# A two-layer graph network kernel: the second edge stage written out with two buffers of relu rows, the node and feed stages written out, gates ahead of the message

## The diff under test

The second edge stage runs all its steps as straight code. Relu rows have two buffers used by turns (the second one lies in the weights of layer 0, which are no longer needed), and so have the factors. Relu of the next step's rows is cut into three parts put behind fixed units (in the first step it stays in one), and the scaling of the vector parts is done tile by tile. On VectorE the chain of the factors starts in the second tile of a step and not in the third, with the statistics of the relu rows put between the tile's operations, and the row statistics of the step after next begin in the fourth tile of a step. The node and feed stages run as straight code with the same work. In layer 0 ScalarE scales the gates of unit B before the message of unit A where it did so after it.

```diff
-            for k in range(-1, 3):
-                step(k, k, 0)
-            with run.Fori(0, LOOPS) as i:
-                for b in range(XB):
-                    step(i * XB + (3 + b), 3 + b, i)
-            for k in range(FULL, S + 1):
+            for k in range(-1, S + 1):
                 step(k, k, 0)
...
-            rows, u = sb("rows", [P, K, D]), sb("u", [P, K, D])
+            rows = sb("rows", [P, K, D])
+            spare = w["t_l0"][:, 0:K * D].rearrange("p (k c) -> p k c", k=K)
+            u_of = (lambda own: lambda g: (own, spare)[g % 2])(sb("u", [P, K, D])[:])
-            r, tmp = sb("r", [P, 2, K]), sb("tmp", [P, 2, K])
+            r, tmp = sb("r", [P, 2, 2, K]), sb("tmp", [P, 2, K])
...
+            if layer == 1:
+                for g in range(STEPS + DEPTH - 1):
+                    body(groups(g, 0), units_before(g), kinds_at(g), g < STEPS - 1, first(g + 1))
+                return
...
-                def relu(g):
+                def relu(g, of):
                     act.wait_ge(negm_ready, g + 1)
-                    act.wait_ge(ns_ready, 2 * g)
-                    act.wait_ge(nv_ready, K * g)
-                    for k in range(K):
-                        nc.scalar.activation(u[:, k], rows[:, k], ACT.Relu, bias=negm[:, k:k + 1]).then_inc(u_ready, 1)
+                    if g >= 2:
+                        act.wait_ge(ns_ready, 2 * (g - 1))
+                        act.wait_ge(nv_ready, K * (g - 1))
+                    for k in of:
+                        nc.scalar.activation(u_of(g)[:, k], rows[:, k], ACT.Relu, bias=negm[:, k:k + 1]).then_inc(u_ready, 1)
...
+                RELU_AT = {"BA": {("A", 0): range(0, 3), ("B", 1): range(3, 6), ("A", 1): range(6, K)}, "A": {("A", 0): range(0, K)}}
+                VECTORS_AT = {"BA": {("B", 0): (1,), ("A", 1): (2,), ("B", 2): (3,)}, "A": {("A", 0): (2, 3)}}
...
-                        after(at[kind], j, kind, at)
                         if layer == 0 and "B" in kinds and kind == kinds[-1]:
-                            scaled_gates(at["B"], j)
-                        if layer == 1 and "A" in kinds and kind == "A":
-                            if j == 0:
-                                vectors(at["A"], 1)
-                            if norm and j == 1:
-                                relu(at["N"])
-                            if norm and j == 3:
+                            if kind == "B":
+                                after(at[kind], j, kind, at)
+                                scaled_gates(at["B"], j)
+                            else:
+                                scaled_gates(at["B"], j)
+                                after(at[kind], j, kind, at)
+                        else:
+                            after(at[kind], j, kind, at)
+                        if layer == 1 and "A" in kinds:
+                            for n in VECTORS_AT[kinds].get((kind, j), ()):
+                                vectors(at["A"], n)
+                            if norm and (kind, j) in RELU_AT[kinds]:
+                                relu(at["N"], RELU_AT[kinds][kind, j])
+                            if norm and (kind, j) == ("A", EG - 1):
                                 vectors(at["N"], 0)
...
-                    dve.wait_ge(nv_ready, K * g)
-                    yield from rsqrt(nc, t, r[:], e, tmp[:], r_ready)
-                    yield
+                    if g >= 2:
+                        dve.wait_ge(nv_ready, K * (g - 1))
+                    yield from rsqrt(nc, t, r[:, g % 2], e, tmp[:], r_ready)
                     yield
...
+                def second_edges(t):
+                    pieces = row_stats(t, 1)
+                    def body(at, base, kinds, norm, ahead):
+                        nonlocal pieces
+                        for j in range(EG):
+                            if norm and j == 1:
+                                straight(pieces)
+                                pieces = row_factors(t, at["N"])
+                            if norm and j == EG - 1 and at["N"] + 1 < STEPS:
+                                if kinds == "A":
+                                    straight(pieces)
+                                rest = row_stats(t, at["N"] + 1)
+                                for k in range(K // 2):
+                                    next(rest)
+                                pieces = chain(pieces, rest)
+                            tile(t, at, j, kinds, lambda: next(pieces, None))
+                        if not norm:
+                            straight(pieces)
+                    return body
```

More of the change, by code:

```diff
@@ L17 @@
 from contextlib import ExitStack
-from itertools import zip_longest
+from itertools import chain, zip_longest
 import numpy as np
@@ L425, in nodes @@
         xs, x1s, gs = grp(io["x"]), grp(io["x1"]), grp(io["g"])
-        LOOPS = (S - 5) // XB
-        FULL = 3 + XB * LOOPS
         def steps(run, step):
-            for k in range(-1, 3):
-                step(k, k, 0)
-            with run.Fori(0, LOOPS) as i:
-                for b in range(XB):
-                    step(i * XB + (3 + b), 3 + b, i)
-            for k in range(FULL, S + 1):
+            for k in range(-1, S + 1):
                 step(k, k, 0)
@@ L576, in step @@
                 def step(k, at, i):
[L577 to L580, removed]
+                    t = Tick(dve, vec, 0, 0, before + sum(ticks(n) for n in range(-1, k)))
                     t.done()
@@ L1026, in scaled_gates, with vectors @@
                     nc.scalar.activation(val[:, j, GATEY:GATE], val[:, j, GATE:VS], ACT.Copy, scale=y_of(g, j)[:, 0:1]).then_inc(gates_ready, 1)
-                def relu(g):
+                def relu(g, of):
                     act.wait_ge(negm_ready, g + 1)
-                    act.wait_ge(ns_ready, 2 * g)
-                    act.wait_ge(nv_ready, K * g)
-                    for k in range(K):
-                        nc.scalar.activation(u[:, k], rows[:, k], ACT.Relu, bias=negm[:, k:k + 1]).then_inc(u_ready, 1)
-                def vectors(g, half):
-                    act.wait_ge(r_ready, g + 2)
[L1038 to L1043, removed]
+                    if g >= 2:
[3 more added lines that the diff above has]
+                        nc.scalar.activation(u_of(g)[:, k], rows[:, k], ACT.Relu, bias=negm[:, k:k + 1]).then_inc(u_ready, 1)
+                def vectors(g, j):
+                    act.wait_ge(r_ready, g + 2)
+                    act.wait_ge(tp_ready["A"], EG * g + j + 1)
+                    for s in range(2):
+                        k = 2 * j + s
+                        nc.scalar.activation(normed[:, j, s * D + C0:(s + 1) * D], u_of(g)[:, k, C0:D], ACT.Copy,
+                                             scale=r[:, g % 2, 1, k:k + 1]).then_inc(nv_ready, 1)
+                RELU_AT = {"BA": {("A", 0): range(0, 3), ("B", 1): range(3, 6), ("A", 1): range(6, K)}, "A": {("A", 0): range(0, K)}}
+                VECTORS_AT = {"BA": {("B", 0): (1,), ("A", 1): (2,), ("B", 2): (3,)}, "A": {("A", 0): (2, 3)}}
                 def body(at, base, kinds, norm, ahead):
@@ L1065, in _ @@
                 if layer == 1:
-                    relu(0)
+                    relu(0, range(K))
                     vectors(0, 0)
+                    vectors(0, 1)
                 move(0, 0, "A", 0, 0)
@@ L1231, in row_stats @@
                         n = t.mark(v.bn_stats(stats[:, 0, k], rows[:, k]))
-                    yield
+                        yield
                     t.wait(n)
@@ L1240, in row_factors @@
                         dve.wait_ge(u_ready, K * g + k + 1 + K)
-                        t.mark(v.bn_stats(stats[:, 1, k], u[:, k, 0:C0]))
-                        m = t.mark(v.bn_stats(stats[:, 2, k], u[:, k, C0:D]))
+                        t.mark(v.bn_stats(stats[:, 1, k], u_of(g)[:, k, 0:C0]))
+                        m = t.mark(v.bn_stats(stats[:, 2, k], u_of(g)[:, k, C0:D]))
                         yield
@@ L1275, in row_factors @@
                         v.tensor_tensor(normed[:, tiles, 0:2 * D].rearrange("p j (s c) -> p j s c", s=2)[:, :, :, 0:C0],
-                                        u[:, row, 0:C0].rearrange("p (j s) c -> p j s c", s=2),
-                                        r[:, 0, row].rearrange("p (j s) -> p j s", s=2).unsqueeze(3).to_broadcast([P, PAIR, 2, C0]),
+                                        u_of(g)[:, row, 0:C0].rearrange("p (j s) c -> p j s c", s=2),
+                                        r[:, g % 2, 0, row].rearrange("p (j s) -> p j s", s=2).unsqueeze(3).to_broadcast([P, PAIR, 2, C0]),
                                         ALU.mult).then_inc(ns_ready, 1)
@@ L1288, in norm_at, with first_edges @@
                     return layer == 1 and g < STEPS - 1
-                ahead_ticks = before + NORMS
                 def ticks_before(g):
-                    return ahead_ticks + sum(ticks(kinds_at(i), norm_at(i)) for i in range(g))
-                def body(at, base, kinds, norm, ahead):
```

(22 more changed lines are left out.)

## What the kernel has to compute

```python
# per edge: the rows of its two end nodes go through relu and the equivariant layer norm
s, v = _eq_ln(node_input, ln1_w0, ln1_b0, ln1_w1)
ms = src_s[edge_src] + dst_s[edge_dst]          # after one linear map each
mv = src_v[edge_src] + dst_v[edge_dst]
w = h @ rw3 + roff                              # radial weights of the edge
o0a = w1 * ms                                   # products with the edge direction Y1
o0b = w4 * (jnp.einsum('eud,ed->eu', mv, Y1) / SQ3)
o1a = (w2 * ms)[:, :, None] * Y1[:, None, :]
o1b = w3[:, :, None] * mv
o1c = w5[:, :, None] * (jnp.cross(mv, Y1[:, None, :]) / SQ2)
ls, lv = _eq_lin(ds, dv, lin_ws, lin_bs, lin_wv)   # values and attention logits
# softmax over the edges of a node, weighted sum into the node, projection,
# then a layer norm and the gated feed-forward part
```

## Baseline

| | |
|---|---|
| median of three runs | 3546.0 us (3539.87 to 3549.02) |
| profiled execution | 3532.82 us, span 3531.2 us |
| VectorE (DVE) busy | 3028.8 us, 86% |
| TensorE (PE) busy | 2545.0 us, 72% |
| ScalarE (ACT) busy | 2161.8 us, 61% |
| GpSimd (POOL) busy | 1536.8 us, 44% |
| DMA over the span | 372.49 MB, mean 105 GB/s |

### Its profile

The page is one execution under the profiler, slowest core; times in us unless marked ns, Lnnn a source line. Parts: engine busy times, 40 slices in busy tenths (PEclk is TensorE's granted clock), DMA queues, the critical chain, the costliest instruction groups (busy, mean ns, idle before and its releaser), DMA issues. The chain is left out here.

```text
span 3531.2 us, 86507 instructions
## 1 busy us (share of the span) xinstructions
PE 2545.0 (72%) x16926; PEld 2197.2 (62%) x16926; DVE 3028.8 (86%) x15269; ACT 2161.8 (61%) x6676; POOL 1536.8 (44%) x1308
## 2 busy tenths in 40 slices
PE   1000499999999588884776777777377569999998
PEld 0000499999999577763666666666266547777776
DVE  7889799999999888886998899988888778888886
ACT  3878566666666344443665566656144378888885
POOL 1434555555555188884444444443177601111111
PEclk9999999999999799996989899999688789999999
DMA  4777422222222055551111111111154466666663
GB/s 181 299 278 290 149 82 87 88 81 88 81 88 86 16 68 69 69 68 42 46 46 47 46 47 45 45 45 36 64 163 161 128 180 141 145 146 144 146 137 53
DMA packets 156441, 372.49 MB, mean 105 GB/s; under 512 B 42298, under 2 KB 85338, under 8 KB 145552
## 3 DMA queue, kind: packets, MB, share of 16 engines
q1 hardware_dynamic: 66640, 249.49, 20.3%
q0 software_dynamic: 89664, 121.73, 18.6%
HBM read 210.91 MB, written 167.15 MB: 107 GB/s over the span
## 5 line engine op out<-in xcount | busy, mean ns | idle before, releaser
L943 PE MATMUL e_tp<-weights_all,e_normed 128*128 128x128 f32 x1176 | 211.6, 292 | 519.2 <-DMA e_normed<-table_g,dst 372.4
L996 ACT COPY e_turned<-e_tp 128x384 f32<-128x384 f32 x980 | 466.7, 476 | 57.0 <-PE e_tp L943 56.1
L943 PEld LDWEIGHTS e_tp<-weights_all,e_normed 128*128 128x128 f32 x1176 | 154.1, 154 | 548.9 <-issue 413.8
L1514 POOL DMA_INDIRECT out<-a_rows,row x196 | 310.8, 1586 | 133.3 <-ACT a_rows L1590 108.3
L916 POOL DMA_INDIRECT e_rows<-out,src x196 | 199.1, 1016 | 380.6 <-ACT e_u L1033 325.6
L1771 POOL DMA_DIRECT2D out<-f_o x98 | 83.5, 852 | 626.2 <-DVE f_o L1826 617.2
L916 POOL DMA_INDIRECT e_normed<-table_g,src x196 | 203.5, 1038 | 305.2 <-PE e_tp L943 281.5
L1590 ACT COPY a_rows<-a_out 128x160 f32<-128x160 f32 x394 | 115.7, 294 | 343.0 <-DMA out<-a_rows,row 182.3
L1546 PE MATMUL a_out<-weights_l,a_turned 128*128 128x160 f32 x788 | 208.9, 350 | 126.6 <-ACT a_turned L1585 124.4
L955 PE MATMUL e_mm<-weights_l,e_turned 128*128 128x160 f32 x784 | 193.2, 330 | 123.9 <-ACT e_turned L996 122.2
L1122 DVE TENSOR_TENSOR e_parts_a<-e_mm,edge_y 128x288 f32<-128x288 f32 x392 | 179.1, 457 | 109.7 <-ACT e_msg L1005 71.1
(11 more groups left out here) (314 smaller groups left out, 9888.2 us busy)
## 6 DMA issues: line engine op xcount, KB each, us to landing
n_x<-in_x SPq DMA_DIRECT2D x28, 1120.0 KB, 7.7
out<-n_x SPq DMA_DIRECT2D x28, 1120.0 KB, 4.3
table_g<-n_g SPq DMA_DIRECT2D x28, 1120.0 KB, 4.9
table_agg<-e_fill SPq DMA_DIRECT2D x49, 640.0 KB
q_x<-out SPq DMA_DIRECT2D x49, 640.0 KB
f_x<-out SPq DMA_DIRECT2D x49, 640.0 KB, 3.9
f_agg<-table_agg SPq DMA_DIRECT2D x49, 640.0 KB, 5.4
out<-f_o POOLq DMA_DIRECT2D x98, 320.0 KB
```

The costliest lines, as they stand in the source:

```text
L943: last = nc.tensor.transpose(tp[:, slot, c * P:(c + 1) * P], src[:, c * P:(c + 1) * P], w["ident"])
L996: nc.scalar.copy(turned[:, KINDS.index(kind), j % RING], tp[:, slot, 0:3 * P]).then_inc(tp_moved, 1)
L1514: dma = nc.gpsimd.indirect_dma_start(table, to, rows[:, i % EG], None, bounds_check=bound, oob_is_err=False, compute_op=ALU.add)
```

## Measured

The edit saved 4.8% of the run time.

The changed kernel takes 3370.32 us, the median of four runs (3369.26 to 3374.2), the kernel before 3542.93 us (3533.22 to 3549.02). The ratio is 0.9517, 95% interval 0.9493 to 0.9541: 172.6 us less. The two profiled executions lie 162.8 us apart (spans of 3531.2 and 3368.4 us).

What follows compares the result with a forecast made beforehand. VectorE was taken to set the second edge stage's pace, and TensorE to nearly fill the first. Savings of 65 + 10 + 18 + 12 = 105 us took 3546 to 3441 us, with 3385 to 3495 in 8 of 10 cases.

Steps and rivals of the forecast that it cites:

- second edge stage, idle time of VectorE: Second edge stage: VectorE's 1.36 us idle per step, mostly waits for gathered rows and message copy, vanishes; 65 us less.
- first edge stage, gates ahead of the message: First edge stage: gates scaled in ScalarE's idle time bring the next turned copy earlier; 10 us less.
- feed loop: Feed stage: VectorE's stops at six loop starts, 17.1 us in all, go away; 18 us with the smaller ones.
- node loop: Node stage: stops of 11.8 and 10.0 us go away, though transfers may hide some; 12 us less.
- since TensorE has only 25 us to give, I take 10: First edge stage: TensorE, busy 755 of 780 us, limits the gain to 10 us, though weight loads wait 29.7 us.
- VectorE's work stays the same: Second edge stage: VectorE's busy time of 15.70 us per step is unchanged, so a step can go to about 15.7 us.
- The strongest way to slower: Second edge stage: fetching straight code stops 3.2 us in each of 48 steps, costing 154 us; kernel 3595 us.

## Looking back

### Why the prediction was right in direction and too small

The main cause of the measured gain is the swap in the first edge stage, with the loops of the node and feed stages and the new order of the second edge stage behind it. The swap lets ScalarE scale the gates before the message of the next unit and no longer between that message and the turned copy (its copy of three transposes, which TensorE's next matmuls read). With the swap alone in the kernel before, the time fell from 3543.91 to 3481.63 us, 62.3 of the 172.6 us. With the loops of the node, feed and second edge stages written out alone it fell by 65.3 us; between the traces the node stage lost 25.8 and the feed stage 29.3 us. The rest came with the new order and the second buffers of the second edge stage, 47 us shorter between the traces, of which writing out its loop alone gave about 2.

The forecast had four terms and was 68 us too small by the medians, 57 us by the traces; 51 us of that are the first edge stage, and the second edge stage, too large by 18 us, hid part of what the loops were short of. Forecast and measured between the traces, in us:

| term | forecast | measured |
|---|---|---|
| second edge stage, idle time of VectorE | 65 | 47 |
| first edge stage, gates ahead of the message | 10 | 61 |
| feed loop | 18 | 28 |
| node loop | 12 | 26 |
| sum | 105 | 162 |

Between the medians it is 172.6 us; the profiled execution before was 10 us faster than its median.

**The step that failed: "since TensorE has only 25 us to give, I take 10".** The mechanism of that paragraph was right: the gates stood between the message and the next turned copy, and TensorE's weight loads waited for that copy. The bound was wrong. It took TensorE's matmul busy time, 755 of 780 us, for the work that must be done. Durations of matmuls in the trace overlap, and their ends are modelled: in one tile 0.62 us lay between the start of three transposes and the next matmul where the changed kernel takes 0.33 us, yet the busy time showed a gap of 0.13 us only. With the gap closed the engine did 4632 matmuls where it had done 4254, in the same 580 us at the same granted clock of 1.00. The rows of the weight loads stood beside it the whole time. They were busy 698.64 of 780 us, so 81 us were free, and their wait ahead of that matmul stands in two rows, of which the forecast read one: 29.7 us put down to the turned copy, and 34.2 us before the same line put down to "issue". Together that is 63.9 us; both rows went with the swap, and the stage lost 61.4. One more run bears the mechanism out: with two idle copies of the gates' size put behind the message in the changed kernel, the stage went from 701.0 back to 762.6 us, though the gates were early, and the two rows came back with 34.1 and 29.0 us.

The Trainium skill states this rule: in "Perfetto Trace Analysis", section "Identifying the Most-Contended Engine", it says that matmul busy share is not a good measure of the distance to the roofline, because matmuls are pipelined, and that the busy share of the weight loads is one of the two to use. This case's trace agrees: 90% against 97% to 98% in the stage before, and only the first left room for what was found.

**The second edge stage: the idle time did not go to zero.** The forecast let all 1.36 us of a step's idle time vanish. Over the stage it fell from 84.6 to 58.4 us, by 26 us, and the other 22 us came from a place the forecast had excluded with "VectorE's work stays the same": its busy time. Straight code gives that much by itself. With the loops written out and the old order kept, VectorE was busy 735.57 us where it was 764.39, but the wait for gathered rows rose from 35.4 to 69.6 us and the stage, with the stretch behind it, gained 2 us. The new order nearly ended that wait (6.6 us left), as forecast, and let the shorter work count. What stayed idle is in part a wait that was there before and grew. The factors' last operation on VectorE stood behind four row statistics (0.99 us in the trace) that the change placed in one block ahead of the fourth tile; ScalarE stood 87.6 us in all for the factors (64.8 before), TensorE 182.5 us for the scaled rows (111.8 before), and VectorE 45.0 us for the message (36.7 before). With those four statistics left to the gaps between a tile's operations the kernel took 3341.96 us, the stage 746.1 instead of 776.3 us, ScalarE's wait for the factors fell to 42.9 us, and VectorE's idle time to 29.2 us at equal busy time. The mean granted clock of that stage rose too, from 0.91 to 0.94, and what part of the 30 us that gave is open. That VectorE sets the pace was right; that nothing else would come late was not. The stage would then have lost 77 us, more than the 65 forecast.

**The loops: right cause, sizes too small.** In the feed stage the forecast counted the six visible stops of VectorE, 17.1 us; the stage lost 28 us. What the forecast put at nothing are three rows in which VectorE stood behind an earlier instruction of its own, about 0.2 us at a time, 42 to 45 times each, where the loop runs 42 groups: 11.2, 9.7 and 7.1 us, 28.0 in all, and none of it in the straight code. Part of these gains came back as longer waits for other engines (for ScalarE's `f_y` 26.6 us where it was 7.6), so how the 28 us divide is open. In the node stage the listed stops add up to 21.8 us, two behind each jump back; the stage lost 26 us, and the last 4 are not accounted for. The forecast took 12, on the thought that transfers would hide part. Nothing shows that they did: the DMA share rose from 0.68 to 0.74 in that stretch.

**The strongest way to slower did not come.** It was that straight code would be fetched with a stop of 3.2 us in each step of the second edge stage. With the loops written out alone that stage and the stretch behind it changed by 2 us, and VectorE showed no "issue" stop there. The stops belong to the jump back of the long loop bodies, six groups of the feed stage or four of the node stage; the loop of the second edge stage, one step long, had none.

The Trainium skill names a mechanism, in "Runtime: NRT & Kernel Launch", section "Instruction fetch mechanics": prefetch is sequential, and a taken branch to a target outside a small window forces a fetch before execution goes on. The traces agree as far as they go: stops at the loop starts of the long bodies, none in the short one, none in straight code. No run here varied the length of a body.

### What to carry to other kernels

Where TensorE looks full, read its headroom from the weight loads, from every row of their waits (those marked "issue" too) and from the starts of successive matmuls, not from the matmul busy time, before using it as a floor. On an engine that works in order, look at what stands between the last result and the copy that the next engine waits for, and move work that is not urgent into the wait ahead of it. When a chain is moved earlier, look where its last operation now stands: leaving out one block of 0.99 us ahead of it took 30 us off the stage here.

### What the runs showed of the hardware that was not expected

- TensorE at 97% matmul busy time (755.49 of 780 us) the first edge stage still had 8% of its time to give (762.4 to 701.0 us) at an unchanged granted clock (1.00 from 500 to 1080 us in both traces).
- The same VectorE operations took 29 us less busy time (764.39 to 735.57 us for the second edge stage) with the loop written out and nothing else changed in that stage; as the wait for gathered rows grew by 34 us, that was worth about 2 us.
- A loop of one step of about 94 VectorE instructions had no visible stop at its back edge; writing out the loops of four and six groups took 26 and 28 us off their stages.
- In the feed stage with its loop VectorE stood 28.0 us behind its own earlier instructions, about 0.2 us at a time; in the straight code it did not.
